# Router of the experts moved into the last attention group, expert weights loaded over x, and six unread products at the seam to layer 1

**Trace summary.** One profiled execution on the slowest core, in us unless ns is written; L12 is line 12 of the kernel. 1 busy time (PEld: TensorE's weight loads), 2 busy tenths in 40 slices (PEclk: granted clock), 3 DMA queues, 4 the chain that ended last, 5 costly groups with the idle time before them and its releaser, 6 DMA issues. The chain is left out here.

```text
span 617.7 us, 10023 instructions; the slowest of 8 cores (607.0 to 617.7 us)
## 1 busy us (share of the span) xinstructions
PE 525.6 (85%) x3300; PEld 465.3 (75%) x3300; DVE 380.0 (62%) x1038; ACT 309.1 (50%) x780; POOL 247.7 (40%) x307
## 2 busy tenths in 40 slices
PE   1867999999989889898899955959999996689995
PEld 1765888898788778786778845859999996377774
DVE  5675777466776666867756435625788665365551
ACT  3635777574685775756746311325643432024561
POOL 1124568334485584764651014212322222214450
PEclk9968899999999999999899995989999999789987
DMA  7540100201102003010010106898776740000000
GB/s 210 130 137 17 35 1 3 86 1 29 57 2 86 2 1 85 2 36 0 2 35 1 35 0 206 148 153 326 272 250 229 250 136 10 1 1 2 1 2 14
DMA packets 24379, 46.19 MB, mean 75 GB/s; under 512 B 3465, under 2 KB 17169, under 8 KB 24329
## 3 DMA queue, kind: packets, MB, share of 16 engines
q1 hardware_dynamic: 24329, 45.56, 25.4%
HBM read 45.34 MB, written 0.22 MB: 74 GB/s over the span
## 5 line engine op out<-in xcount | busy, mean ns | idle before, releaser
L1627 PE MATMUL e_psU<-e_xt,e_w_raw 128*128 128x212 f32 x448 | 93.5, 355 | 8.9 <-DVE e_gf L1769 8.9
L1627 PEld LDWEIGHTS e_psU<-e_xt,e_w_raw 128*128 128x128 f32 x448 | 80.9, 197 | 10.6 <-DVE e_gf L1769 8.8
L1844 POOL TENSOR_TENSOR e_gl<-e_gf,e_gh 128x212 fp32r<-128x212 f32 x56 | 37.1, 663 | 105.2 <-ACT e_gh L1707 105.2
L690 ACT ACTIVATE l_pr<-l_pr,l_nm 120x964 f32<-120x964 f32 (+4 forms) x56 | 56.1, 1001 | 39.2 <-DVE l_nm L845 39.2
L698 ACT ACTIVATE l_pth<-l_psP 128x480 fp32r<-128x480 f32 (+2 forms) x104 | 50.6, 535 | 39.4 <-PE l_psP L552 39.1
L851 DVE TENSOR_TENSOR l_ptl<-l_psP,l_pth 128x480 fp32r<-128x480 f32 (+2 forms) x104 | 59.7, 612 | 9.8 <-ACT l_pth L698 9.3
L65 PE MATMUL l_psS<-l_kh,l_qh 128*120 128x512 f32 (+4 forms) x104 | 44.0, 424 | 22.0 <-DVE l_nm L845 22.0
L65 PE MATMUL l_psO<-l_pth,l_vh 128*128 128x240 f32 (+1 forms) x192 | 56.9, 296 | 1.9 <-DVE l_ptl L851 1.9
L845 DVE CUSTOM_DVE_ANT_0 l_pr<-l_psS,g_mask 120x964 f32<-120x964 f32 (+3 forms) x48 | 55.1, 1147 | 4.6 <-PE l_psS L67 4.6
L65 PE MATMUL l_psJ<-l_wh,l_xh 128*128 128x256 f32 (+2 forms) x148 | 51.0, 344 | 7.9 <-ACT l_vraw L658 6.8
L66 PE MATMUL l_psO<-l_ptl,l_vh 128*128 128x240 f32 (+1 forms) x192 | 53.4, 278 | 0.0
(11 more groups left out here) (249 smaller groups left out, 1406.2 us busy)
## 6 DMA issues: line engine op xcount, KB each, us to landing
e_w_raw<-in_w_experts SPq DMA_DIRECT2D x28, 768.0 KB, 4.9
c_w_raw<-in_w_experts SPq DMA_DIRECT2D x8, 384.0 KB, 6.0
c_raw<-in_w_qkv_c SPq DMA_DIRECT2D x8, 328.0 KB, 5.1
l_wraw<-in_w_qkv_b SPq DMA_DIRECT2D x4, 512.0 KB, 5.6
l_woraw<-in_w_o_b SPq DMA_DIRECT2D x4, 512.0 KB, 5.3
l_wraw<-in_w_qkv_a SPq DMA_DIRECT2D x4, 512.0 KB, 6.0
l_woraw<-in_w_o_a SPq DMA_DIRECT2D x4, 512.0 KB, 3.7
c_lr<-in_lora SPq DMA_DIRECT2D x3, 448.0 KB, 18.3
```

Source lines behind the costliest of these rows:

```text
L690: act.activation(x, x, ACT.Exp, scale=-1.0, bias=nm[0:r, c:c + 1], accum_out=rs[0:r, s:s + 1]).then_inc(probs, 1)
L1627: mm = pe.matmul(psU[n % NU][:, j * NS:(j + 1) * NS], W.raw[:, i % W.ring, c:c + P], xt[:, k, :], start=k == 0, stop=k == KT - 1)
L1844: pool.tensor_tensor(gl[:, n % G4, :], gf[:, n % G4, :], gh[:, n % G4, :].bitcast(F32), ALU.subtract).then_inc(g_lo, 1)
```

**Old kernel.**

| | before |
|---|---|
| three runs, us | 614.74, 625.51, 628.56 (median 625.51) |
| the profiled execution, us | 619.48, span of its slowest core 617.7 |
| spans of the 8 cores, us | 607.0 to 617.7 |
| mean granted clock of TensorE, by core | 0.946 to 0.963 |
| busy share in the span: TensorE, VectorE, ScalarE, GpSimd | 85%, 62%, 50%, 40% |
| `l_psS` score products, L65: busy, idle before them (ended by VectorE's `l_nm`) | 44.0 us, 22.0 us |
| `e_psU` expert products, L1627: records, mean of one | 448, 355 ns |
| `e_w_raw` loads: count, size, issue to landing | 28, 768 KB, 4.9 us |
| `c_lr` loads: count, size, issue to landing | 3, 448 KB, 18.3 us |

**Reference program.**

```python
xn = _layernorm(x, axis=-1)
s = _L0_attn_ref(xn, ...)                 # attention "a": 16 heads, 4 key heads, q and k normalised, rope
g = _silu(_L0_ffn_ref(xn, ...))           # attention "b" + residual, then 8 experts, 2 chosen per token
x = x + s * g
xn = _layernorm(x, axis=-1)
s = _L1_attn_ref(xn, ...)                 # windowed attention
g = _silu(_L1_ffn_ref(xn, ...))           # 8 small experts with adapters
return x + s * g

# inside _L0_ffn_ref, behind its attention:
h = rmsnorm(x, ff_ln_w)
logits = h @ gate_w
top_vals, top_idx = jax.lax.top_k(logits, K)
gates = jax.nn.softmax(top_vals, axis=-1)
for e in range(E):
    we = jnp.sum(gates * (top_idx == e), axis=-1)
    out = out + we[:, None] * (jax.nn.silu(h @ w1[e]) * (h @ w3[e]) @ w2[e])
return out + x
```

**Patch.** The norm, transposes and router of the layer-0 experts leave `layer0_experts` and are issued in `layer0_attentions` at steps 51 to 60; the ring of expert weights is placed on the bytes of `xh`, `xl` and a part of `wraw`, and its first four loads are issued in the attention block once the last projection is done. The step tables of the groups change (the first group has its own), `V_SPLIT`, `V_LOW`, `MASK_FIRST` and the places of the gain tables too, and one load at the start waits for x. The clear of `lr` is cut into 8 pieces and the adapters' loads come two turns later. Four products that nobody reads follow the last expert product, two precede the first transposes of `layer1`.

```diff
+def unused_products(pe, G, bank, columns, n):
+    for _ in range(n):
+        pe.matmul(bank[:], G["ident"][:], columns, start=True, stop=True)
...
-    PRODUCT = {0: -13, 1: -11, 2: -10, 3: -9, 4: -8, 5: -7}
-    COPY = {k: k - 11 for k in range(6)}
-    STAT = {0: -9, 1: -7, 2: -6, 3: -5}
-    NORM = {r: STAT[r] + 2 for r in range(4)}
-    ROPE = {r: STAT[r] + 3 for r in range(4)}
-    TURN = {r: STAT[r] + 4 for r in range(4)}
-    SPLIT = {r: STAT[r] + 5 for r in range(4)}
-    V_SPLIT, V_LOW, W_SPLIT = -4,-3, (-15, -13)
+    PRODUCT = {**{0: -12, 1: -11, 2: -10, 3: -9, 4: -8, 5: -7}, "is": "PRODUCT"}
+    COPY = {**{0: -11, 1: -10, 2: -9, 3: -8, 4: -7, 5: -6}, "is": "COPY"}
+    STAT = {**{0: -10, 1: -7, 2: -6, 3: -5}, "is": "STAT"}
+    NORM = {**{0: -8, 1: -5, 2: -4, 3: -3}, "is": "NORM"}
+    ROPE = {**{0: -8, 1: -4, 2: -3, 3: -2}, "is": "ROPE"}
+    TURN = {**{0: -6, 1: -3, 2: -2, 3: 0}, "is": "TURN"}
+    SPLIT = {**{0: -5, 1: -2, 2: -1, 3: 1}, "is": "SPLIT"}
+    AT_START = {"PRODUCT": (-12, -11, -10, -9, -8, -7), "COPY": (-11, -10, -9, -8, -7, -7), "STAT": (-9, -7, -6, -5), "NORM": (-7, -6, -5, -4), "ROPE": (-6, -4, -3, -2), "TURN": (-5, -4, -2, -2), "SPLIT": (-3, -1, 0, 1)}
+    V_SPLIT, V_LOW, W_SPLIT = -2, -1, (-15, -13)
     O_MUL, O_ADD = 11, 12
-    MASK_FIRST = ()
-    KEY_GAINS, QUERY_GAINS = (2, 7), 9
+    MASK_FIRST = (1, 6)
+    KEY_GAINS, QUERY_GAINS = (1, 6), 10
+    ROWS_STAT, ROWS_NORM, ROWS_TURN, ROWS_ROUTE, ROWS_TOP, ROWS_POWER, ROWS_SHARES = 51, 52, 54, 57, 58, 58, 60
...
+            sp.wait_ge(x_in[1], 16 * (1 + len(SLOTS)))
             weights(0, 1)
...
+                if i == NGR + 1:
+                    sp.wait_ge(product, 6 * NGR)
+                    for j in range(M["W"].ring):
+                        M["W"].load(sp, j)
...
+            def turn_rows(t):
+                o_, n = SLOTS[t]
+                if t == 0:
+                    pe.wait_ge(copied, 6 * NGR)
+                pe.wait_ge(M["normed"], t + 1)
+                for k in range(KT):
+                    c = k * NS + o_
+                    mm = pe.transpose(psJ[:, c:c + n], M["xs"][0:n, t, k * P:(k + 1) * P], G["ident"][0:n, 0:n])
+                mm.then_inc(M["x_turned"], 1)
+            def route_rows():
+                pe.wait_ge(M["v_in"], 32)
+                pe.wait_ge(M["x_whole"], 1)
+                for t, (o_, n) in enumerate(SLOTS):
+                    for k in range(KT):
+                        mm = pe.matmul(psJ[0:n, ROUTES + t * E:ROUTES + (t + 1) * E], M["xt"][:, k, o_:o_ + n], M["gw"][:, k, :],
+                                       start=k == 0, stop=k == KT - 1)
...
+                if s == ROWS_TURN:
+                    turn_rows(0)
+                    turn_rows(1)
+                if s == ROWS_ROUTE:
+                    route_rows()
...
+                if s == ROWS_STAT:
+                    rows_statistics()
+                if s == ROWS_NORM:
+                    rows_normed()
+                if s == ROWS_TOP:
+                    rows_top()
+                if s == ROWS_SHARES:
+                    shares_of_two(dve, R, M["powers"])
+                    weights_of_experts(dve, G, R)
...
# layer1, TensorE
+            unused_products(pe, G, psJ, L["W"].raw[:, 0, 0:512], 2)
             for t in range(NX):
                 turn_x(t)
...
# layer0_experts, TensorE (its opening transposes and router products are gone)
                 if n >= LAG:
                     down(n - LAG)
+            unused_products(pe, G, psU[0], W.raw[:, 0, 0:512], 4)
...
# layer0_experts, GpSimd
-            pool.wait_ge(var, 1)
-            pool.tensor_tensor(rstd[:], rin[:], G["mhalf"][:, 0:2], ALU.pow).then_inc(x_rs, 1)
-            pool.memset(L["lr"][:], 0.0).then_inc(lr_clear, 1)
+            lr = L["lr"][:].rearrange("p e n -> p (e n)")
+            piece = lr.shape[1] // CLEAR
             for n in range(STEPS):
+                for c in range(2 * n, min(2 * n + 2, CLEAR)):
+                    pool.memset(lr[:, c * piece:(c + 1) * piece], 0.0).then_inc(lr_clear, 1)
```

More of the change, by code:

```diff
@@ L175, with __init__ @@
     BLOCK = KT * 2 * P + HID
-    def __init__(self, S, w, ring):
+    def __init__(self, S, w, ring, raw=None):
         self.w, self.ring, self.groups = w, ring, w.shape[0]
-        self.raw = S.sb("w_raw", [P, ring, self.GB * self.BLOCK])
+        self.raw = raw if raw is not None else S.sb("w_raw", [P, ring, self.GB * self.BLOCK])
         self.loaded = [S.sem(f"w_loaded{i}") for i in range(ring)]
@@ L193, in wait_loaded, with layer0_attentions @@
         eng.wait_ge(self.loaded[i % self.ring], 16 * (i // self.ring + 1))
-def layer0_attentions(nc, G, a):
+def layer0_attentions(nc, G, a, M):
     NGR, TILES, PT = 2 * HKV, QT + 1, 2
@@ L220, in layer0_attentions @@
     LAG = 2
-    PRODUCT = {0: -13, 1: -11, 2: -10, 3: -9, 4: -8, 5: -7}
-    COPY = {k: k - 11 for k in range(6)}
-    STAT = {0: -9, 1: -7, 2: -6, 3: -5}
-    NORM = {r: STAT[r] + 2 for r in range(4)}
-    ROPE = {r: STAT[r] + 3 for r in range(4)}
-    TURN = {r: STAT[r] + 4 for r in range(4)}
-    SPLIT = {r: STAT[r] + 5 for r in range(4)}
-    V_SPLIT, V_LOW, W_SPLIT = -4,-3, (-15, -13)
+    PRODUCT = {**{0: -12, 1: -11, 2: -10, 3: -9, 4: -8, 5: -7}, "is": "PRODUCT"}
[7 more added lines that the diff above has]
+    V_SPLIT, V_LOW, W_SPLIT = -2, -1, (-15, -13)
     O_MUL, O_ADD = 11, 12
-    MASK_FIRST = ()
-    KEY_GAINS, QUERY_GAINS = (2, 7), 9
+    MASK_FIRST = (1, 6)
+    KEY_GAINS, QUERY_GAINS = (1, 6), 10
     LAST_PRODUCT = {0: 1, 1: 3, 2: 4, 3: 5}
+    ROWS_STAT, ROWS_NORM, ROWS_TURN, ROWS_ROUTE, ROWS_TOP, ROWS_POWER, ROWS_SHARES = 51, 52, 54, 57, 58, 58, 60
+    ROUTES = KT * NS
+    R = M["R"]
     GCOLS = 2 * D + GW
@@ L244, in at @@
     def at(table, s):
-        return [(i, r) for i in range(NGR) for r, o in table.items() if TILES * i + o == s]
+        first = AT_START[table["is"]]
+        found = [(0, r) for r in range(len(first)) if first[r] == s]
+        return found + [(i, r) for i in range(1, NGR) for r, o in table.items() if r != "is" and TILES * i + o == s]
     def group_at(offset, s):
@@ L298, in layer0_attentions @@
     with Scope(nc, "l0") as S:
-        xh, xl = S.sb("xh", [P, KT, T + NS], F32R), S.sb("xl", [P, KT, T + NS], F32R)
-        wraw = S.sb("wraw", [P, KT, GCOLS])
-        wh, wl = S.sb("wh", [P, KT, GCOLS], F32R), S.sb("wl", [P, KT, GCOLS], F32R)
+        XB, WB = 4 * KT * (T + NS), 4 * KT * GCOLS
+        xh, xl = M["place"]("xh", [P, KT, T + NS], F32R, 0), M["place"]("xl", [P, KT, T + NS], F32R, XB)
+        wraw = M["place"]("wraw", [P, KT, GCOLS], F32, 2 * XB)
+        wh, wl = M["place"]("wh", [P, KT, GCOLS], F32R, 2 * XB + WB), M["place"]("wl", [P, KT, GCOLS], F32R, 2 * XB + 2 * WB)
         tk = {"a": S.sb("tka", [P, NT, 3, D]), "b": S.sb("tkb", [P, NT, 2, D])}
@@ L483, in _ @@
                     tables_in(sp, "a", ta_in)
+                if i == 2:
+                    sp.dma_start(M["lnw"][:], a["ff_ln_w"]).then_inc(M["v_in"], 16)
+                    sp.dma_start(M["gw"][:], a["gate_w0"]).then_inc(M["v_in"], 16)
+                    sp.dma_start(M["gl1"][:], a["gate_lora1"]).then_inc(M["gate1_in"], 16)
+                    sp.dma_start(M["gw1"][:], a["gate_w1"]).then_inc(M["gate1_in"], 16)
+                if i == NGR + 1:
+                    sp.wait_ge(product, 6 * NGR)
+                    for j in range(M["W"].ring):
+                        M["W"].load(sp, j)
                 if 0 <= i - 2 < NGR:
@@ L589, in project @@
                 mm.then_inc(filled, 1)
+            def turn_rows(t):
[14 more added lines that the diff above has]
+                                       start=k == 0, stop=k == KT - 1)
+                pe.wait_ge(M["gate1_in"], 32)
+                for k in range(KT):
+                    c = ROUTES + (2 + k) * E
+                    mm = pe.matmul(psJ[:, c:c + E], M["gl1"][:, k * P:(k + 1) * P], M["gl1"][:, HID:HID + E], start=True, stop=True)
+                mm.then_inc(M["logits"], 1)
             pe.wait_ge(ident_in, 16)
@@ L705, in sums, with rows_whole @@
                 act.activation(rsum[:, lo:COLS], psP[fill["sums", q, 0] % NPB][:, lo:COLS], ACT.Copy).then_inc(sums_out, 1)
+            def rows_whole():
+                act.wait_ge(M["v_in"], 32)
+                act.wait_ge(M["x_turned"], len(SLOTS))
+                for k in range(KT):
+                    x = act.activation(M["xt"][:, k, :], psJ[:, k * NS:(k + 1) * NS], ACT.Copy, scale=M["lnw"][:, k:k + 1])
+                x.then_inc(M["x_whole"], 1)
             weights(0, 0)
@@ L729, in _ @@
                     sums(ends[s - LAG - 1])
+                if s == ROWS_TURN:
+                    rows_whole()
+                if s == ROWS_POWER:
+                    act.wait_ge(M["shifted"], 1)
+                    act.activation(R["g"][:, 1, :], R["g"][:, 0, :], ACT.Exp).then_inc(M["powers"], 1)
                 for p in range(2):
@@ L891, in add_out, with rows_statistics, rows_normed, rows_top @@
```

(93 more changed lines are left out.)

**Outcome.** New time over old: 0.945, so faster.

| | before | changed |
|---|---|---|
| runs of the first comparison, us | 614.74, 617.87, 625.51, 628.56 | 581.72, 583.24, 599.00, 622.26 |
| median of all, us | 621.69 | 591.12 |
| ratio | | 0.945, 95% interval 0.934 to 0.957 |
| profiled execution, us | 619.48, span 617.7 | 583.24, span 581.4 |
| mean granted clock, by core | 0.946 to 0.963 | 0.978 to 0.997 |

In some runs a die ran at a lower clock and longer; the ratios leave them out (here 625.51 and 628.56 us before, 599.00 and 622.26 us changed). The change makes the kernel 5.5% faster, about 34 us by the runs of the ratio; 14.6 us were forecast.

A forecast was written before the change was run, and what follows sets the result against it. TensorE was taken to idle at the seam to the experts behind a chain through every engine, and again at layer 1's seam. Sum: 619.5 - 12.6 - 2.5 + 3.5 - 0.5 - 2.5 = 605 us, range 597 to 615.

The forecast's parts named there:

- the shifted steps and the mask order: Attention groups: the changed step tables and masking order may give 0 to 3 us; counted as 0.5 us in the sum.
- The router inside the attention: Attention's last group, steps 51 to 60: moved norm and router work falls where TensorE waits for VectorE, costing 3 to 4 us.
- The seam to the experts: Last attention projection to first expert product: only last add and join remain, so expert products start near 368.5, 12.6 us earlier.
- The clock at the start of the experts: First expert products: 22 records at full clock instead of the low one save 2 to 3 us more.
- The strongest counter-case: Expert stage bound by loads, router stretching attention by 10 us or more, unread products delaying layer 1: 622 us.
- The unread products: Seam to layer 1: four before the join, two before the transposes keep the clock up and save 2 to 3 us.
- The start: Kernel start: the delayed weight load costs about 1 us.

**Why the prediction was wrong in size.**

The change made the kernel 5.5% faster (ratio 0.945, interval 0.934 to 0.957; 591 against 622 us in the median). Faster was forecast, but 605 us and at best 597. The largest part of the gain was one that the forecast had all but left out.

**The main cause.** Of the 36.8 us between the spans (610.2 to 573.4, medians of the cores), 14.0 lie in the attention, whose second to fifth group shrank from about 41.0 to 37.7 us each. TensorE's waits there fell from 24.2 to 10.9 us, nearly all of them for VectorE's mask of a score tile. With the whole issue order of before put back into the changed kernel, groups took 41 us, the waits for the mask were 22.0 us again and the time 596.4 us (ratio 0.968).

In the kernel before, such a mask stands behind two multiplications of a rope. These are VectorE's rows and, below, TensorE's at the same time; the 0.16 us ahead of the rope is no wait for another engine:

```profile
208.50 0.69 DVE L823 TENSOR_TENSOR l_m<-l_m,l_tka 128x512 f32<-128x512 f32 x1 [0.16 <-issue]
209.26 0.69 DVE L825 TENSOR_TENSOR l_m<-l_m,l_tka 128x512 f32<-128x512 f32 x1
210.01 1.08 DVE L845 CUSTOM_DVE_ANT_0 l_pr<-l_psS,g_mask 120x904 f32<-120x904 f32 x1
```

```profile
211.24 0.47 PE L65 MATMUL l_psS<-l_kh,l_qh 128*120 128x512 f32 x1 [1.63 <-DVE l_nm L845]
```

In this group TensorE waits 1.63 us here, 1.27 us at a second such mask and 0.56 us for roped heads; in the changed kernel the same group has 0.7 us of waits.

It takes both parts of the new order. With the mask order of before and the new step tables a group took 40.0 us. With the new mask order and the step tables of before it took 41.0 us: TensorE then waited 1.5 us for the roped heads that it transposes. Only together did they give 37.7 us. The tables put the first key half's rope two steps earlier, into a step where VectorE must wait for ScalarE's norm of the same heads. The mask order puts that step's mask ahead of this wait: it starts 3.1 us earlier, TensorE does not wait 1.64 us for it, and the roped heads are still in time. Putting only that one tile's mask back cost the same as putting both back (40.0 us). The places of two smaller parts of the schedule (the split of the values, the gain tables) stayed new in these runs, so their part is not shown.

The Trainium skill, "PSUM — Partial Sum Buffer", section "Engine vs sequencer instructions", calls VectorE's queue a strict FIFO. The trace of the kernel with that one mask put back agrees: the mask, whose scores were ready, stood behind a rope that waited 1.72 us for ScalarE.

**The step that failed: "the shifted steps and the mask order may give 0 to 3 us".** They gave 13.4 us, by the run with the whole order put back. With 3 to 4 us given back for the router the forecast had the attention 2 us longer, and it became 14.0 us shorter: 16 of the 20 us by which the sum missed the stages' gain (34.7 against 14.6 us). The 22.0 us of idle time ahead of the score products stood on the page before, and the rows above stood in its timeline. The forecast read these waits as a reason why more work would cost time, and did not ask what a new order would take out of them, four groups over.

**The router inside the attention, forecast at 3 to 4 us.** It cost about 0.1 us: with the router inside and the old order, the last two groups took 31.1 and 19.9 us against 31.0 and 19.9 before, and with the new order groups 1 to 7 took 242.3 us with the router inside and 242.2 without. The work on TensorE was smaller than assumed, since it ran at the full clock (four records of transposes 0.53 us, the router's products 0.82 and 0.61 us). That the work on VectorE fell where nothing waited for that engine is an inference from the unchanged periods. Busy time added to an engine is not time added to the end.

**The seam to the experts, forecast at 12.6 us.** It gave 13.0 (15.2 to 2.2 us). With the router and the first loads put back behind the join and the new order kept, the 15.2 us were there again and the kernel took 598.8 us (ratio 0.972). This was read rightly from the timeline.

**The clock at the start of the experts, forecast at 2 to 3 us.** (The forecast's own figures, 22 records at 0.51 instead of 0.355 us, would make 3.4.) The stage from the first to the last expert product lost 6.0 us (130.3 to 124.3), 3 to 5 us by kernels of one chip. The granted clock is 1.00 from the first product, where it was 0.50 before. The trace prices this, as an estimate: the length of the low stretch times the share not granted was 2.6 us at the stage's opening (mean of the cores; 1.4 to 3.1) and is 0, as forecast. Over the whole stage it fell from 4.1 to 0.6 us: six of eight cores had a second low stretch before, two have one now (on the slowest, 0.50 from 390 to 395 us, at the end of a wait of 3.05 us). TensorE's wait for VectorE's `e_gf` fell from 8.9 to 4.6 us on the slowest cores, but all of its idle time in the stage only from 6.4 to 5.7 us in the mean. How the remaining 2 to 3 us divide between fuller buffers and later adapter loads stays open; no run separates them. The strongest counter-case, that an earlier start would only run into longer waits for loads, did not come.

**The unread products, forecast at 2 to 3 us.** The clock did what was read: without them the granted clock was 0.50 and then 0.62 over the seam and the first key product took 3.45 us instead of 1.94. Their worth is not settled. Layer 1 took 87.4 instead of 86.4 us in the median of the cores and 87.9 instead of 85.8 in the mean, as three of eight cores took 83.4 us with them and none took less than 87.4 without. So the forecast was about right by the mean and over twice too high by the median; the kernel's ratios (0.953 without, 0.945 with) overlap in their intervals. The other 1.4 of the 2.4 us that layer 1 lost were not tried by a run. In the kernel before its low clock cost 9.3 us by the same estimate as above, without the unread products 7.0 and in the changed kernel 4.2; its cores spread from 87.0 to 91.4 us.

**The start, forecast to cost 1 us** through the delayed load: nothing was to be seen (57.0 and 57.1 us to the first transposes of probabilities, with the cores 2.8 us apart before and 5.0 us changed).

**What to carry to other kernels.**

When TensorE waits for one small instruction of a busy engine, look at what stands ahead of it in that engine's order: here two multiplications of a rope, and, once the rope was moved earlier, also a wait of 1.7 us for a third engine. Try the order of the queue and the schedule's tables together: here the tables alone gave about 0.9 us a group, the order alone nothing, and both 3.3, and four such groups are worth as much as a whole seam. Work moved off a seam into a stage with slack was nearly free even where TensorE looked 85% busy, and this seam's worth could be read straight from the timeline.

**What the runs showed of the hardware.**

- An elementwise scaling of 122x256 took 6.14 us on VectorE in the kernel before, while GpSimd cleared 80x7168 elements in 6.07 us; the same scaling of the same rows took 0.34 us in the attention block of the changed kernel. The two engines' spans end together before. The Trainium skill, "SBUF — State Buffer", section "SBUF: two separate sides", tells of a port pair that VectorE and GpSimd lock against each other for a whole instruction. The trace agrees: the scaling started 0.08 us after the clear, ended 0.15 us after it, and ran 18 times as long as alone. The expert loads that ran beside it are not the reason: the next scaling, of 90x256, took 0.33 us with the DMA engines still 96% busy. So almost 6 of the 15.2 us at the join were this, by an estimate from these rows; no run took the clear alone away.

```profile
L1795 DVE TENSOR_SCALAR e_xs<-g_x,e_rstd 122x256 f32<-122x256 f32 x1 | 6.1, 6135 | 0.8 <-POOL e_rstd L1840 0.8
L1841 POOL MEMSET c_lr<- 80x7168 f32 x1 | 6.1, 6068 | 0.0
...
L1795 DVE TENSOR_SCALAR e_xs<-g_x,e_rstd 90x256 f32<-90x256 f32 x1 | 0.3, 332 | 0.0
```

- The granted clock stayed at 1.00 (2.4 GHz) over the seam to layer 1 with gaps of 1.7 us (between the unread products) and 0.7 us (behind them), and was 0.50 (1.2 GHz) after a gap of 7.8 us without them. Products that nobody reads kept it up just as well.
- In the attention one short stretch at a granted clock of 0.50 costs 1.6 us. It came on five cores of the changed kernel behind a wait of 2.8 us (fifth group 37.4 us) and not on three, which have the same wait (35.9 us). So whether the clock falls differs between cores that run the same instructions.
- The second to fourth period of a group agrees to 0.1 us between the cores of a run, while the expert stage differs by 3 to 10 us between them (128.5 to 131.3 us with the router put back, 125.1 to 134.7 us with one mask put back on the slower chip).
